# Zeroing, c's loads, windows and output transposes rearranged in a three-stage fusion kernel

## The chip, the cores and the metric

The kernel runs on one core of one Trainium2 chip. The metric is the device time of one execution in microseconds (us). PE is TensorE, DVE is VectorE, ACT is ScalarE, POOL is GpSimd, SP is SyncE, which here only issues DMA transfers.

## The reference, cut to what matters

Four sequences (batches) of 768 tokens with 192 features are built from image pixels and text embeddings. Each then goes through four transformer layers with 12 heads of 16 features, a small feed-forward block with a norm, one more attention with relative positions, and a mixture of experts. A layer mixes two attentions:

```python
s1 = 1.0 - jnp.einsum('bhld,bhrd->bhlr', c, c) / denom + eye      # cosine of c with itself
p1 = jax.nn.softmax(s1, axis=-1)
s2 = jnp.einsum('bhld,bhrd->bhlr', q, k) * scale
p = BETA * p1 + (1.0 - BETA) * jax.nn.softmax(s2, axis=-1)
ctx = jnp.einsum('bhlr,bhrd->bhld', p, v)
attn_out = layer_norm(ctx @ Wo[i] + bo[i] + x, g1[i], b1[i])
h = jax.nn.gelu(attn_out @ Wi[i] + bi[i], approximate=False)
x = layer_norm(h @ Wo2[i] + bo2[i] + attn_out, g2[i], b2[i])
```

The last attention ("tail") adds to its scores a term that depends on the clipped distance of the tokens: beyond 16 tokens to either side it is a constant per query and side.

## The kernel before, in words

Three programs follow one another: `embed` builds the tokens, `layers` does all attention, `experts` the mixture. The change is in `layers` alone.

**Phases.** Two batches are in work at a time, in two slots. In each phase one slot is in attention while the other does its dense work (projections, norms, feed-forward). `PHASES` lists them: P (dense work alone), then twice A0, B, A, B, A, B, A, B3, AT, BT, then Z (dense work alone). A0 to B3 are the sixteen layer phases, of 144 units each; AT and BT are the four tail phases, of 72 units each. A unit is the score matmuls of two heads for one block of 128 keys and one half of the queries (PE L906), and its exponential on ACT (L1108). Every second unit is followed by the products with v (L920). Twelve units make a run (four heads, one half): its sum is copied out of PSUM to OS by DVE (L1286, event `evac`), transposed back by PE (L966, event `norm`) and divided by DVE.

**Order.** `Stream.ordered` writes all events of all engines in one list, and every engine takes its own events from it in that order. A phase is a list of steps, one unit to a step. The dense items are laid over the steps: an item has a cost, a `gap` moves the place on by so many steps, and the rate is cost / (DENSE_END - gaps), so that they end at the step `DENSE_END` of the phase. A third list of a phase holds events at fixed steps; negative steps lie in the phase before. Steps that are empty at the end of a phase's list are dropped.

**Maxima.** Before the dot product's softmax the kernel finds each row's maximum: 144 jobs a phase, each one score matmul into one of three PSUM banks (L937, in a tail a second one that adds the window, L944) and a reduction by DVE (L1265, in a tail L1262). The three banks also take all dense products and the output transposes. When the 48 jobs of a group of four heads are done, DVE forms their negative (L1214, L1225), PE transposes it, and SP writes it to the scratch MD or RD and reads it back as rows of AQ (`biasdma`); the group's first dot product waits for those rows. In a tail 64 jobs, the lead, come before the first unit.

**Windows.** For the tail each head's relative scores near the diagonal go through the scratch XD, which must be zero elsewhere: SP writes 33 columns of each row (L1612) and reads them back skewed into a window of 128 x 6 x 192 a head (L1607, event `win`). Twelve windows have two places for four heads: DW0, and CLR, which in the layer phases holds c. DVE corrects each window with the constant of the right side (L1234, event `fix`, six operations of 128x192 a head). `win` and the first `fix` events have fixed steps; the later ones stand in `FIX_AT` at a job's number. XD is zeroed once: ACT issues twelve transfers (L1657) at its first event after P.

**c.** A layer phase begins with c's runs. Event `ldc` loads the groups of c into CLR (SP, L1532 in `load`); in `pre_items` the loads stand behind the stores of c (L1545, L1546). In BT they wait until 48 units' scores are done, since CLR holds windows. `ldq` loads q and k (AQ, AK) for the maxima.

**Tail biases.** `addb` adds the output bias to X on POOL (L1501); DVE's evacuations of `yo` (L1299) and `wo` (L1429) wait for it. `ln_r` is the norm's reciprocal root on POOL (L1489, L1452 to L1458), between DVE's statistics (`ln_s`, `ln_a`) and its scaling (`ln_g` L1354, `ln_h` L1362).

## Time and profile before

| | us |
|---|---|
| three runs | 5476.94 (median), 5473.2, 5484.48 |
| profiled execution | 5469.53 |
| its span | 5467.7 |
| PE busy in the span | 4566.2 |
| DVE busy | 2858.4 |
| ACT busy | 2369.8 |
| POOL busy | 951.6 |

The profile is of one execution. Busy times overlap. In rows of waits the three numbers are the total in us, how many, and the longest; in rows of a timeline the bracket holds the idle time of the engine just before the row and what ended it. PEclk is the clock that TensorE was granted, as a share of 2.4 GHz; its two levels are 1.0 and 0.5 (1.2 GHz).

### The profile page before, as it was taken

Reading aid. Unit: us, or ns where it says so; the run is one execution under the profiler, and the core shown is the slowest. Engines: PE = TensorE matmul, PEld = TensorE weight load, DVE = VectorE, ACT = ScalarE, POOL = GpSimd, SP = SyncE. Lnnn points to the kernel's source line nnn. Section 1 sums busy time; section 2 is a strip of 40 time slices with the busy share of each in tenths; the row PEclk is TensorE's granted clock in tenths of the full one; section 3 lists DMA queues with packets and bytes.
Section 4 is the critical chain, followed back from the end, with each engine's and each line's share of the span. In section 5 each row is a group of like instructions: output and inputs, shape, how many; then the busy total and the mean of one; then the engine's idle time right before and its main releaser. Section 6 shows DMA issues by size and latency. Waiting matters only on the chain. (4 is left out here: it accounts for less than half of the span.)

```text
span 5467.7 us, 73023 instructions
## 1 busy us (share of the span) xinstructions
PE 4566.2 (84%) x28170; PEld 1960.0 (36%) x28170; DVE 2858.4 (52%) x7033; ACT 2369.8 (43%) x3133; POOL 951.6 (17%) x1599
## 2 busy tenths in 40 slices
PE   1388899888988889997889889988898899884885
PEld 1123333333333344543333333333333354432553
DVE  2266565565565655453655656556556664542112
ACT  0265656656656532222556565665665413021110
POOL 4120211212202020111112021121220202021111
PEclk9699999999999998877999999999999889686997
DMA  4610202202102031301121030230221302212342
GB/s 135 249 55 19 66 23 65 66 15 72 49 21 83 6 75 39 85 27 46 35 69 49 20 84 7 60 86 1 66 63 28 75 20 53 55 58 72 95 109 72
DMA packets 241375, 324.45 MB, mean 59 GB/s; under 512 B 66263, under 2 KB 220995, under 8 KB 237712
## 3 DMA queue, kind: packets, MB, share of 16 engines
q1 hardware_dynamic: 230080, 279.03, 18.6%
q10 hardware_dynamic: 4816, 31.88, 1.5%
q0 software_dynamic: 6144, 9.02, 0.8%
q8 instruction: 216, 3.54, 0.3%
q14 instruction: 119, 0.97, 0.1%
HBM read 187.38 MB, written 136.84 MB: 59 GB/s over the span
## 5 line engine op out<-in xcount | busy, mean ns | idle before, releaser
L1108 ACT ACTIVATE E<-PS 128x768 f32<-128x768 f32 x2592 | 2027.0, 810 | 1979.1 <-PE PS L906 1449.8
L1265 DVE TENSOR_REDUCE MX<-PS 128x1 f32<-128x384 f32 x2304 | 1186.4, 549 | 599.0 <-PE PS L937 591.3
L920 PE MATMUL PS<-E,VV 128*32 128x384 f32 x10368 | 1154.1, 517 | 1.2 <-ACT E L1108 0.6
L937 PE MATMUL PS<-AK,AQ 64*128 64x384 f16 x2880 | 772.0, 350 | 182.7 <-DVE MX L1265 96.0
L906 PE MATMUL PS<-AQ,AK 64*128 64x384 f16 x2880 | 495.7, 343 | 75.0 <-DMA AQ<-scratch_RD 47.6
L1489 POOL TENSOR_SCALAR NEWTON<-MV 128x6 f32<-128x6 f32 x54 | 12.9, 239 | 2800.7 <-DVE MV L1332 2800.7
L906 PE MATMUL PS<-CLR 64*128 64x384 f16 x2304 | 393.9, 338 | 78.6 <-DMA CLR<-scratch_PDI 66.3
L1262 DVE TENSOR_REDUCE MX<-PS 128x3 f32<-128x384 f32 x576 | 304.0, 553 | 249.5 <-PE PS L944 180.8
L906 PEld LDWEIGHTS PS<-AQ,AK 64*128 64x128 f16 x2880 | 139.1, 94 | 719.4 <-issue 352.4
L937 PEld LDWEIGHTS PS<-AK,AQ 64*128 64x128 f16 x2880 | 235.4, 97 | 405.4 <-DVE MX L1265 183.5
L1286 DVE COPY OS<-PS 128x384 f32<-128x384 f32 x216 | 119.7, 554 | 443.4 <-PE PS L920 441.8
L1000 PE MATMUL PS<-XT,Wi 96*128 96x384 f32 x768 | 325.1, 525 | 24.4 <-DVE F L1307 14.5
L920 PEld LDWEIGHTS PS<-E,VV 128*32 128x32 f32 x10368 | 209.1, 110 | 375.6 <-issue 363.4
L906 PEld LDWEIGHTS PS<-CLR 64*128 64x128 f16 x2304 | 110.9, 93 | 582.0 <-ACT E L1108 267.5
L1475 POOL TENSOR_SCALAR SQT<-F,AB 96x768 f32<-96x768 f32 x84 | 185.3, 2206 | 513.0 <-DVE AB L1444 405.0
L1000 PE MATMUL PS<-XT,Wqkcv 96*96 96x384 f32 x544 | 235.9, 519 | 30.4 <-DVE MX L1265 27.1
L1132 ACT ACTIVATE XT<-PS 96x384 f32<-96x384 f32 x134 | 65.1, 487 | 356.0 <-PE PS L979 354.9
L1873 PE MATMUL PSX<-xgT,w 96*128 96x460 f32 x512 | 205.0, 559 | 17.0 <-ACT xgT L1833 17.0
L989 PE MATMUL PS<-Wqkcv,XT 96*128 96x192 f32 x816 | 195.3, 367 | 13.3 <-DVE MX L1265 5.9
L966 PE MATMUL PS<-idf,OS 128*128 128x128 f32 x648 | 120.6, 297 | 96.1 <-DVE MX L1265 43.5
L1000 PEld LDWEIGHTS PS<-XT,Wi 96*128 96x128 f32 x768 | 122.0, 188 | 145.7 <-issue 68.0
L944 PE MATMUL PS<-DW,idf 128*128 128x160 f32 (+2 forms) x512 | 172.6, 428 | 0.0
(203 smaller groups left out, 4984.6 us busy)
## 6 DMA issues: line engine op xcount, KB each, us to landing
scratch_PDI<-PARTS SPq DMA_DIRECT2D x220, 288.0 KB, 3.9
CLR<-scratch_PDI SPq DMA_DIRECT2D x136, 192.0 KB, 3.6
scratch_XD<-DW ACTq DMA_DIRECT2D x12, 1914.0 KB, 30.8
DW<-scratch_XD SPq DMA_DIRECT2D x32, 576.0 KB, 6.7
AK<-scratch_PDI SPq DMA_DIRECT2D x80, 192.0 KB, 3.5
AQ<-scratch_PDI SPq DMA_DIRECT2D x80, 192.0 KB, 3.8
CLR<-scratch_PDI SPq DMA_DIRECT2D x136, 96.0 KB, 2.5
w<-in_W SPq DMA_DIRECT2D x16, 768.0 KB, 5.7
```

The lines of the kernel that those rows point to most:

```text
L906: last = v.eng.matmul(PS[:, slot + par, 0:HALF], keys[rows(par), pair, kt * P:(kt + 1) * P], queries[rows(par), pair, half * HALF:(half + ...
L920: last = v.eng.matmul(PS[32 * j:32 * j + 32, AVB, 0:HALF], VV[:, v.attn, kt, (g * G + j) * (DH + 1):(g * G + j) * (DH + 1) + 32], half_of( ...
L937: last = v.eng.matmul(out, AQ[rows(par), pair, qt * P:(qt + 1) * P], AK[rows(par), pair, half * HALF:(half + 1) * HALF], start=True, stop= ...
L944: last = v.eng.matmul(out[:, k0 - half * HALF:k1 - half * HALF], idf[:], window(2 * pair + par)[:, qt, x0:x0 + k1 - k0], start=False, stop ...
L966: last = v.eng.transpose(PS[:, bank, t * P:(t + 1) * P], OS[:, run % 2, t * P:(t + 1) * P], idf[:])
L989: last = v.eng.matmul(PS[:, bank, (t % 2) * 256:(t % 2) * 256 + D], XT[:, c, t * P:(t + 1) * P], weights[:, c, :], start=(c == 0), stop=(c ...
L1000: last = v.eng.matmul(out, weights[:, c, :], half_of(XT[:, c, :], half), start=(c == 0), stop=(c == 1))
L1108: v.inc(v.eng.activation(halves(exp_tile(u)), src, ACT.Exp, bias=bias, scale=scale), "e_act")
L1262: v.inc(dve.tensor_reduce(MX6[:, qt, h, 3 * half:3 * half + 3], src.rearrange("p (t s) -> p t s", t=3), AX.X, ALU.max), "max_dve")
L1265: v.inc(dve.tensor_reduce(MX[:, half, h * NT + qt:h * NT + qt + 1], src, AX.X, ALU.max), "max_dve")
L1475: v.link(pool.tensor_scalar(spread, ftile(v, o, m), by, None, ALU.mult), "pool_step")
L1873: last = pe.matmul(PS[:, 2 + 2 * (q % 2) + half, 0:CAP], w1[:, u, c, half * HID + jj * P:half * HID + (jj + 1) * P], xgT[:, u % 2, c, :], ...
```

## The change

- **Zeroing.** The twelve transfers are no longer issued by ACT in one row, but by SP, four in each of the phases 2, 3 and 4, at the steps 20, 50, 80 and 110. SP waits for the memsets (`const_ready`) before its first event.
- **A0** begins with seven empty steps, and its post items are those of a tail: bias, transposes of CTX and the products `wo` stand together before the first unit.
- **BT.** The windows of group 1 now go to DW0, those of groups 0 and 2 to CLR (in AT it is as before). So `win 0` is loaded ahead of the phase and `win 1` at its start. The loads of c move from the dense items to step 112, the end of the phase, and wait for all 72 units.
- **Corrections.** Heads 8 and 9 stay on DVE; the other ten go to POOL, as one multiplication into a new tile BAND and one addition for each two of the six blocks, each operation waiting for the one before. The first four heads stand eleven steps ahead of AT and seven ahead of BT, the next four at the jobs 8 and 24, the last ones at 96 and 97.
- **Transposes.** A run's `norm` stands four steps behind its last product, not two.
- **Gaps.** In every norm the gap around the reciprocal root grows from 3.2 to 4.2 and the spaces from 0.6 to 0.8 steps; the gaps ahead of the post items grow by one (layers) or two (tails). The tails' lead has eight empty steps in front, not six. `DENSE_END` stays.

```diff
-def norm_items(stage, shifted, space=0.6):
+def norm_items(stage, shifted, space=0.8):
-    yield from (item(0, "ln_a", stage), item(0, "ln_r", stage), gap(3.2))
+    yield from (item(0, "ln_a", stage), item(0, "ln_r", stage), gap(4.2))
...
-        yield from (gap(4), *begun_items("bo", "yo"), gap(2))
+        yield from (gap(6), *begun_items("bo", "yo"), gap(2))
     else:
-        yield gap(3)
+        yield gap(4)
...
-FIX_AT = {32: 2, 56: 3, 96: 4, 104: 5}
+FIX_AT = {8: 2, 24: 3, 96: 4, 97: 5}
+FIX_DVE = (8, 9)
...
-    return attention_steps(runs, [0] * 6 + [2] * 32,
+    return attention_steps(runs, [0] * 8 + [2] * 32,
...
-    for u in range(2 * len(blocks) + 4):
+    for u in range(2 * len(blocks) + 6):
...
-                norms.append((u + 2, (run, kind, g, half)))
+                norms.append((u + 4, (run, kind, g, half)))
...
-FIX = [(n, "fix", h) for h, n in enumerate((0, 0, 3, 5))]
+XZ = 12
+FIX = [(0, "fix", h) for h in range(G)]
...
-    "A0": (layer_steps(), [*tail_post_items(1, False), *start_items(1), *pre_items(1, 2, True, True)], LOADS),
+    "A0": ([()] * 7 + layer_steps(), [*tail_post_items(1, True), *start_items(1), *pre_items(1, 2, True, True)], LOADS),
...
-           [(-14, "win", 0), (-14, "win", 1), *[(-8 + n, *fix) for n, *fix in FIX], *LOADS]),
-    "BT": (tail_steps(), [*tail_post_items(0, True), *start_items(0), *pre_items(0, 2, True, False)],
-           [(-10, "win", 1), (0, "ldq", 0), (0, "win", 0), *LOADS[1:], *[(5 + n, *fix) for n, *fix in FIX]]),
+           [(-14, "win", 0), (-14, "win", 1), *[(-11 + n, *fix) for n, *fix in FIX], *LOADS]),
+    "BT": (tail_steps(), [*tail_post_items(0, True), *start_items(0), *pre_items(0, 2, False, False)],
+           [(-10, "win", 0), *[(-7 + n, *fix) for n, *fix in FIX], *LOADS[0:1], (0, "win", 1), *LOADS[1:],
+            *[(112, "ldc", g) for g in range(NG)]]),
...
+            for k in range(XZ // 3 if 2 <= i < 5 else 0):
+                place[20 + 30 * k].append((i, "xz", XZ // 3 * (i - 2) + k))
...
+        def window(v, h):
+
+            return (DW1 if (h // G == 1) != (v.kind == "BT") else DW0[:])[:, h % G]
...
+        def pool_fix(v, h):
+
+            pool = v.eng
+            w = window(v, h)
+            v.wait_ge(f"win_in{h}", 16, "bs_dve", 0)
+            for t in range(0, NT, 2):
+                v.link(pool.tensor_tensor(BAND[:], MASK[:].unsqueeze(1).broadcast_to([P, 2, WIN]),
+                                          RE[:, v.attn, t:t + 2, h:h + 1].broadcast_to([P, 2, WIN]), ALU.mult),
+                       "pool_step")
+                ins = pool.tensor_tensor(w[:, t:t + 2], w[:, t:t + 2], BAND[:], ALU.add)
+                if t + 2 < NT:
+                    v.link(ins, "pool_step")
+            v.inc(ins, "fix_pool")
...
-                read = () if v.attn is None else ("sc_ps", 48 if v.tail else 24 * (g + 1))
+                read = () if v.attn is None else ("sc_ps", 72 if v.tail else 24 * (g + 1))
...
-                    v.wait_ge("sc_ps", {"AT": (-72 * 4, -72), "BT": (0, -24)}[v.kind][g], "xd_w0", 0, "xd_w1", 0, "xd_w2", 0)
+                    v.wait_ge("sc_ps", {"AT": (-72 * 4, -72), "BT": (-24, 0)}[v.kind][g], "xd_w0", 0, "xd_w1", 0, "xd_w2", 0)
```

## Rows read from the trace of the kernel before

**Rows 1.** Page, part 1: busy us, share of the span, instructions.
```profile
PE 4566.2 (84%) x28170; PEld 1960.0 (36%) x28170; DVE 2858.4 (52%) x7033; ACT 2369.8 (43%) x3133; POOL 951.6 (17%) x1599
```

**Rows 2.** Waits of PE, whole span: total us, times, longest.
```profile
PE PS L906 <- DMA AQ<-scratch_RD: 47.6, 2, 24.0
...
PE PS L966 <- DVE MX L1265: 43.5, 58, 2.0
...
PE PS L966 <- DVE OS L1286: 33.6, 34, 5.6
```

**Rows 3.** Timeline of PE, start of the first A0: start, us, [idle before].
```profile
208.53 0.82 PE L906 MATMUL PS<-CLR 64*128 64x384 f16 x4 [66.31 <-DMA CLR<-scratch_PDI]
...
228.13 0.50 PE L937 MATMUL PS<-AK,AQ 64*128 64x384 f16 x1 [9.16 <-DMA AQ<-scratch_PDI]
```

**Rows 4.** Timeline of ACT and its queue, end of P.
```profile
138.64 16.41 ACTq L1657 DMA_DIRECT2D scratch_XD<-DW  x11
```

**Rows 5.** Four windows: length, busy us by engine, PEclk, DMA share, GB/s.
```profile
140.00:210.00 70.00, 3.10 (x20) 2.12 (x18) 1.34 (x3) 0.93 (x2) 12.28 (x10) 0.54 0.98 384
1289.00:1507.00 218.00, 195.34 (x1322) 72.60 (x1319) 129.40 (x312) 127.57 (x166) 39.77 (x66) 0.96 0.15 42
2289.10:2391.50 102.40, 94.53 (x296) 50.65 (x296) 61.39 (x158) 5.19 (x8) 7.75 (x30) 0.50 0.10 27
2534.80:2565.60 30.80, 11.47 (x44) 6.01 (x44) 1.12 (x2) 1.62 (x2) 0.00 (x0) 0.50 0.41 121
```

**Rows 6.** Timeline of SP's queue, end of P.
```profile
188.72 5.08 SPq L1532 DMA_DIRECT2D CLR<-scratch_PDI  x4
```

**Rows 7.** Timeline of SP's queue in the first BT.
```profile
2529.82 2.53 SPq L1532 DMA_DIRECT2D CLR<-scratch_PDI  x4
...
2551.39 1.29 SPq L1566 DMA_DIRECT2D AQ<-scratch_RD  x4
```

**Rows 8.** Waits of PE in the units of the first BT (2372 to 2600).
```profile
PE PS L906 <- DMA AQ<-scratch_RD: 23.6, 1, 23.6
PE PS L937 <- DVE MX L1262: 7.0, 2, 6.7
```

**Rows 9.** Timeline of DVE in the first BT, two corrections of two heads each.
```profile
2451.48 4.04 DVE L1234 SCALAR_TENSOR_TENSOR DW<-MASK,RE,DW 128x192 f32<-128x192 f32 x12
...
2462.35 8.29 DVE L1234 SCALAR_TENSOR_TENSOR DW<-MASK,RE,DW 128x192 f32<-128x192 f32 x12
```

**Rows 10.** Groups of POOL, whole span: count, busy us, mean ns, idle before.
```profile
L1475 POOL TENSOR_SCALAR SQT<-F,AB 96x768 f32<-96x768 f32 x84 | 185.3, 2206 | 513.0 <-DVE AB L1444 405.0 <-ACT F L1147 89.0 <-DMA scratch_PDI<-PARTS 12.3
...
L1501 POOL TENSOR_TENSOR XX<-XX,brow 128x384 f32<-128x384 f32 x48 | 46.6, 998 | 0.0
...
L1510 POOL TENSOR_TENSOR SQT<-T 128x384 f32<-128x384 f32 x51 | 42.1, 826 | 449.0 <-DVE T L1377 449.0
```

**Rows 11.** Timeline of DVE, start of the first AT.
```profile
1960.33 4.04 DVE L1234 SCALAR_TENSOR_TENSOR DW<-MASK,RE,DW 128x192 f32<-128x192 f32 x12 [2.07 <-DMA DW<-scratch_XD]
...
1976.39 0.56 DVE L1299 TENSOR_TENSOR T<-PS,XX 128x384 f32<-128x384 f32 x1 [1.52 <-PE PS L989]
```

**Rows 12.** Waits of PE in the lead of the first AT (1964 to 2074).
```profile
PE PS L937 <- DVE MX L1262: 7.1, 7, 3.9
...
PE PS L1000 <- DVE MX L1262: 2.7, 2, 2.4
```

**Rows 13.** Timeline of DVE, start of the first BT.
```profile
2282.54 0.56 DVE L1429 TENSOR_TENSOR XX<-PS,XX 128x384 f32<-128x384 f32 x1 [2.56 <-PE PS L989]
```

**Rows 14.** Waits of PE in the lead of the first BT (2274 to 2372).
```profile
PE PS L937 <- DVE MX L1262: 6.0, 7, 1.9
PE PS L937 <- issue: 4.6, 1, 4.6
```

**Rows 15.** Timeline of DVE in a layer phase, first norm.
```profile
1098.12 0.74 DVE L1354 SCALAR_TENSOR_TENSOR A<-T,MV,brow 128x192 f32<-128x192 f32 x2 [1.74 <-POOL SD L1458]
```

**Rows 16.** Timeline of PE in the same stretch.
```profile
1099.39 0.33 PE L937 MATMUL PS<-AK,AQ 64*128 64x384 f16 x1 [1.43 <-DVE MX L1265]
```

More of the change, by code:

```diff
@@ L254, in tail_post_items @@
     if tail:
-        yield from (gap(4), *begun_items("out", "wo"), gap(2))
+        yield from (gap(6), *begun_items("out", "wo"), gap(2))
     else:
-        yield gap(3)
+        yield gap(4)
         for pair in range(3):
@@ L520 @@
                "ge": (("gelu_act", 1),), "hx": (("hx_dve", 1),), "xx": (("xx_dve", 1),), "bs": (("bs_dve", 1),),
-               "ln_a": (("lnv_dve", 1),), "ln_r": (("lnr_pool", 1),), "fix": (("fix_dve", 1),),
+               "ln_a": (("lnv_dve", 1),), "ln_r": (("lnr_pool", 1),),
                "negmax": (("neg_dve", 1),), "ct": (("chh_act", 1),), "cm": (("cm_pool", 1),),
@@ L543, in count @@
             self.add(i, "ab_dve", 1)
+        elif name == "fix":
+            self.add(i, "fix_dve" if x[0] in FIX_DVE else "fix_pool", 1)
         elif name == "store":
@@ L741, in layers @@
         NEWTON = sb("NEWTON", [P, 4, 2 * NT, HB], F32)
+        BAND = sb("BAND", [P, 2, WIN], F32)
         NORM2 = sb("NORM2", [P, 2 * NT, HB], F32)
@@ L753, in layers @@
         DW1 = CLR[:].rearrange("p a h t -> p (a h t)").bitcast(F32).rearrange("p (h t x) -> p h t x", h=G, t=NT)
-        window = lambda h: (DW1 if h // G == 1 else DW0[:])[:, h % G]
+        def window(v, h):
+            return (DW1 if (h // G == 1) != (v.kind == "BT") else DW0[:])[:, h % G]
         VROW = H * (DH + 1) + DH - 1
@@ L817, in layers @@
         xd_zero = sem("xd_zero")
-        XZ = 12
         XZW = 2 * S * H * XL // (XZ * P)
@@ L909, in pe_scores @@
                 for par in range(2):
-                    last = rel_window(v, window(2 * pair + par), kt, half, slot + par) or last
+                    last = rel_window(v, window(v, 2 * pair + par), kt, half, slot + par) or last
             v.inc(last, "sc_ps")
@@ L934, in pe_max @@
             if v.tail and i % (4 * NT) == 0:
-                v.wait_ge("fix_dve", 2 * pair + 2)
+                v.wait_ge("fix_dve", 2) if pair == 4 else v.wait_ge("fix_pool", 2 * pair + 2 - 2 * (pair > 4))
             out = PS[:, v.bank(use), 0:HALF]
@@ L944, in pe_max @@
                     last = v.eng.matmul(out[:, k0 - half * HALF:k1 - half * HALF], idf[:],
-                                        window(2 * pair + par)[:, qt, x0:x0 + k1 - k0], start=False, stop=True,
+                                        window(v, 2 * pair + par)[:, qt, x0:x0 + k1 - k0], start=False, stop=True,
                                         skip_group_check=True)
@@ L1228, in fix_window @@
         def fix_window(v, h):
-            w = window(h)
+            w = window(v, h)
             v.wait_ge(f"win_in{h}", 16)
@@ L1266, in dve_event @@
                           "max_dve")
-            elif event == "fix":
+            elif event == "fix" and x[0] in FIX_DVE:
                 fix_window(v, *x)
@@ L1479, in pool_split @@
                 v.inc(pool.tensor_tensor(low, spread, high, ALU.subtract), "split_pool")
+        def pool_fix(v, h):
+            pool = v.eng
+            w = window(v, h)
+            v.wait_ge(f"win_in{h}", 16, "bs_dve", 0)
[7 more added lines that the diff above has]
+            v.inc(ins, "fix_pool")
         def pool_event(v, event, x):
@@ L1504, in pool_event @@
                 pool_split(v, state, *x)
+            elif event == "fix" and x[0] not in FIX_DVE:
+                v.wait_ge("fix_pool", x[0] - 2 * (x[0] > FIX_DVE[0]))
+                pool_fix(v, x[0])
             elif event == "cs":
@@ L1606, in sp_event @@
                                   [[H * XL - 1, P], [P * H * XL, NT], [1, WIN]])
-                    v.inc(sp.dma_start(window(h), src), f"win_in{h}", 16)
+                    v.inc(sp.dma_start(window(v, h), src), f"win_in{h}", 16)
             elif event == "xd":
@@ L1631, in sp_event @@
                 load_first(sp, lambda ins: v.inc(ins, "w_first", 16), v.phase.first)
+            elif event == "xz":
+                k, = x
+                sp.dma_start(XD.rearrange("s t h x -> (s t h x)").rearrange("(i p x) -> i p x", i=XZ, p=P)[k],
+                             DW0[:].rearrange("p h t x -> p (h t x)")[:, 0:XZW]).then_inc(xd_zero, 16)
             elif event == "w_rest":
@@ L1651, in _ @@
                 act.wait_ge(const_ready, 1)
-                zeroed = False
                 for i, event, *x in STREAM.events:
-                    if i and not zeroed:
-                        zeroed = True
-                        for k in range(XZ):
-                            act.dma_start(XD.rearrange("s t h x -> (s t h x)").rearrange("(i p x) -> i p x", i=XZ, p=P)[k],
-                                          DW0[:].rearrange("p h t x -> p (h t x)")[:, 0:XZW]).then_inc(xd_zero, 16)
                     act_event(at[i], event, x)
@@ L1691, in _ @@
                 sp.wait_ge(blk_in, 16 * 16)
+                sp.wait_ge(const_ready, 1)
                 for i, event, *x in STREAM.events:
```

## The prediction

> **What bounds the kernel now.** I read the slices of the page first, then the waits of TensorE over the whole span, then each long wait in the timeline. TensorE is busy for 84% of the span [rows 1], so a step saves time only where it closes one of TensorE's gaps. Three gaps are single and long: 66.3 us before the first score matmul of the first A0, 9.2 us ten units later, and twice 24 us (47.6 in all) for rows read back from scratch RD [rows 2, 3]. The others are many and short, most of them where TensorE stands before a PSUM bank that VectorE has not emptied.
>
> The sum is made against the profiled execution (5469.5 us, span 5467.7). It stands 7.4 us under the median of 5476.9; I carry the difference over to the median.
>
> **Zeroing spread (first A0).** ScalarE issues eleven of the twelve zeroing transfers in one row at 138.6 [rows 4]. From 140 to 210 the transfers run at 384 GB/s with the DMA engines 98% busy, TensorE idles, and its clock is 0.54 on average, its lower level of 1.2 GHz nearly throughout [rows 5]. In that crowd c's stores and loads stand: SyncE can issue the four loads of c's first group only at 188.7 [rows 6], and the scores start at 208.5 [rows 3]. After the change nothing but the stores themselves lies before these loads. The four stores of c's first half can be issued at 141 to 143 (their operands are ready), land some 4 us later by the page's medians (3.9 us), the four loads go out at 146.5 and land at 151 or 152. Meanwhile TensorE does the twelve transposes and 24 matmuls of the tail's begun items, which now stand before the units: about 2.8 + 5.3 us from 142.2 on, to about 151. The first exponential so starts at 153, not 209: 56 us. The loads for the maxima (9.16 us waited [rows 3]) land at about 168 by the same counting, TensorE comes to them at 163.5: 4.5 us still waited, 4.7 gained. The 7.5 us of work done ahead then is missing from the phase. Sum **-68**; bounds -55 (c's loads 10 us later, and 3 more waited for the maxima) and -78 (no wait left at all).
>
> The transfers themselves go to SyncE's queue in the phases 2 to 4, one each at steps 20, 50, 80 and 110. Queued behind one is what SyncE issues next; at 384 GB/s its 1.96 MB take 5.1 us [rows 5]. The rows of maxima that go through scratch at units 43, 75 and 107 are needed at units 72, 96 and 120, 13 units of 1.5 us at the least later; c's stores in these phases come after step 90 and their loads are needed at the next phase. So they are covered: **0**, bounds 0 and 12 x 5 = +60 if the cover is gone each time. The new wait of SyncE for the constants costs nothing: they are ready before the loads it already waits for.
>
> **c's loads of BT.** In BT SyncE reaches the first load of c, which waits until 48 units' scores are done, and behind it in the queue stand the stores and the rows of the third group's maxima, which unit 48 itself needs. The load goes out at 2529.8, the rows are read back only at 2551.4 [rows 7], TensorE waits 23.6 us [rows 8], 24.0 in the other BT. AT has no such load and no such wait. Moved to step 112, behind the whole phase, the loads free the rows: **-47.6**. TensorE comes back at the lower clock, 0.50 until 2565.6, with 11.5 us of work in it [rows 5], which costs 5.7 at half speed: twice, **-11**. Bounds -40 and -65.
>
> What the loads cost at their new place: they need all 72 units' scores, so they go out when the next phase begins, sixteen of them ahead of the sixteen for the maxima, some 10 us of issuing. A0 now has seven empty steps and the begun items first (CTX's transposes, 24 matmuls), about 10 us, so c's first group (four loads, landed 6 us after the start) is not late. What stands open is that the evacuation, the transposes and the copies before them no longer have units beside them: **+4** once (bounds 0 and +12). In the second BT nothing follows but the tail: 0.
>
> **Windows corrected on GpSimd.** VectorE takes 4.04 us for two heads [rows 9]; GpSimd is to take six operations of 128x384 a head. Its multiplication of this size takes 0.83 us, its addition with a broadcast operand 1.00 [rows 10]; with the semaphore between them 0.98 an operation, 5.9 us a head, 23.5 for four (bounds 21.8 and 26). They come at eleven steps (AT) and seven (BT) ahead of the phase, and GpSimd's bias additions to X now stand behind them in its queue; before, those were long done.
> AT: the first window lands at 1960.3; 23.5 + 1.0 later, at 1984.9, the first addition lets VectorE evacuate yo, which it did at 1976.4 [rows 11]: +8.5, of which I take **+7.5**, since the evacuations then follow without gaps. What goes is VectorE's stop of 4 us for heads 4 and 5 and again for 6 and 7 in the lead: TensorE's waits of 3.9 and 2.4 us [rows 12], **-6.3**.
> BT: the windows of group 0 now go to CLR and land at about 2263, so GpSimd is done at 2286.6 and the first addition at 2287.6, 5 us after VectorE's old evacuation at 2282.5 [rows 13]; but the old phase then waited 4.6 us for its first windows [rows 14], so the first job starts 1.6 earlier. Of the 6.0 us of bank waits [rows 14] 5 go with the corrections of heads 2 to 7. At job 104 VectorE's correction took 8.29 instead of 4.04 us [rows 9], and TensorE waited 6.7 [rows 8]; heads 10 and 11 leave VectorE, 8 and 9 will now be slowed by them, -2.7.
>
> Here the trace speaks against the change, too: those 8.29 us lie where GpSimd was busy with its splits without a break, so both slow each other. The correction of heads 4 and 5 on GpSimd starts where VectorE begins the twelve two-input operations of the first norm: +3 for each of the four phases, by half the 4.25 us lost in that row rounded up; bounds 0 and +8.
> The Trainium skill says why (SBUF — State Buffer, Who interferes with whom): a VectorE instruction with two inputs in SBUF and a GpSimd instruction that reads SBUF exclude each other for the whole instruction. By that rule each of the twelve would stand behind one GpSimd operation, 11 us in place of my 3, and the sum would be some 32 us higher; the row shows 0.35 each, and I go by the row.
>
> The wider gaps have a price in AT alone. Its dense list holds 52.7 of cost and 74.7 of gaps, to be done by step 94; the gaps become 89.5, so the matmuls are packed into 4.5 steps, not 19. TensorE's work is the same, but some 16 jobs of the lead stand without matmuls between them, and stretches of that kind run at the lower clock: 0.50 over the lead of BT, 102 us [rows 5]. 64 jobs there make 1.6 us a job, at most half of it lost: 0 to +13, I take **+5**.
> Together AT +9.2, BT -6.3, each twice: **+6**.
>
> **Transposes two units later, wider gaps: the sixteen layer phases.** TensorE waits 33.6 us for VectorE's copy OS [rows 2]. 10 of them are the starts of AT, and at each of the other 18 starts of a phase the wait of 0.75 stays (empty steps are dropped, so the last transposes of a phase do not move): 10 us are left to gain. The 43.5 us that the same line waits for a bank [rows 2] I leave: the place two units on has the same number of jobs before it. **-10**, bounds 0 and -45.
> In a norm VectorE stands 1.74 us for GpSimd's reciprocal root, and TensorE behind it 1.43 and, right after, more [rows 15, 16]. The gap grows from 3.2 to 4.2 steps of about 1.3 us, which covers the 1.74, and the normalising operations get 0.8 in place of 0.6 steps each. I take the 1.74 for two norms in each of sixteen phases: **-56**; bounds 0 (another bank wait takes its place) and -110 (the whole wait of 3.5).
> The clock: a layer phase has 0.96 on average [rows 5], 8% of 218 us at the lower level, 8.7 us lost a phase. I count nothing back; bounds 0 and -139.
>
> Sum: -68 - 59 + 4 + 6 - 10 - 56 = -183 us; 5476.9 - 183 = **5294 us**.
>
> **Rivals.**
> 1. The clock follows the closed gaps. For it: the lower level appears right behind the waits in the norms. Against: pure maxima run at it without long waits. Half of the 139 and half of the 43.5 come on top: 5202.
> 2. The layer phases stay. For it: banks are what TensorE waits for on most rows, and moved waits show up elsewhere. The 66 return, and AT loses 10 more each: 5380.
> 3. The BT wait stays in another form: the rows of maxima stand behind a store that waits for GpSimd, now busier by 12 us there. Then 59 return: 5353. Against: GpSimd's splits end 40 us before.
> 4. Slower: GpSimd's operation costs far more than 0.98 us, with a broadcast scalar and VectorE against it. Its splits take 2.2 us over twice the size [rows 10]. At 3 us a head takes 18.5, four 74: AT +51 and BT +57 above my sum, and heads 10 and 11 (37 us where 16 are free) +21 in each of four phases: +300, 5594. It decides from about 2.2 us an operation on, where the 183 are used up.
>
> **How the numbers follow.** My forecast 0.50, rival 1 0.18, rival 2 0.19, rival 3 0.07, rival 4 0.05, none of these 0.01. The range 5190 to 5385 takes in rivals 1 to 3 and leaves out rival 4 and the far ends of the clock and the zeroing. Within 0.2% (11 us) counts as no change, about what a measurement of this kernel tells apart: 0.02. Faster 0.93, slower 0.05.
>
> **What would show it.** The first exponential near 153; no wait for AQ from RD in BT; four heads corrected in about 23.5 us on GpSimd and the first yo of AT about 8 us later against the last score of B3; layer phases of 213 to 215 in place of 218 us; SD no longer releasing VectorE. Wrong would be: a correction of over 2 us an operation, waits behind the zeroing in phases 2 to 4, or layer phases unchanged.

## The result and the profile after

The changed kernel takes 5240.98 us (median of four runs, 5231.41 to 5255.44), the kernel before 5475.07 beside it: a ratio of 0.957 (95% interval 0.955 to 0.960), or 234 us less. The forecast was 5294, the range 5190 to 5385: right in direction and inside the range, 53 us too high. The profiled execution, the fastest of the four, took 5231.41 us; its span of 5229.2 is 238.5 shorter than that of before.

Part 1 of the page [rows 1] shows the same 28170 matmuls in less time, and ten of twelve corrections on GpSimd:

```profile
PE 4521.0 (86%) x28170; PEld 1956.5 (37%) x28170; DVE 2787.3 (53%) x6793; ACT 2371.5 (45%) x3133; POOL 1169.9 (22%) x1839
```

In the waits of TensorE over the whole span (total us, times, longest) the row for AQ from scratch RD is gone [rows 2], the waits of the output transposes, now L977, have fallen from 43.5 and 33.6. Two new ones are there: the products with v, now L931, wait for VectorE's copy OS (no such row before), and twice some 12 us are waited for T.

```profile
PE PS L931 <- DVE OS L1297: 44.6, 46, 1.4
PE PS L977 <- DVE MX L1276: 38.7, 76, 0.9
...
PE PS L948 <- DVE T L1310: 23.6, 2, 12.3
...
PE PS L977 <- DVE OS L1297: 15.0, 20, 0.8
```

TensorE's timeline (start, us, idle before) at the first A0 answers to [rows 3]: the scores start 55 us earlier, and the maxima still wait for their loads.

```profile
153.83 0.82 PE L917 MATMUL PS<-CLR 64*128 64x384 f16 x4 [5.44 <-DMA CLR<-scratch_PDI]
...
174.62 0.50 PE L948 MATMUL PS<-AK,AQ 64*128 64x384 f16 x1 [11.45 <-DMA AQ<-scratch_PDI]
```

Windows (columns as in [rows 5]) of the first AT lead, the first BT and two layer phases:

```profile
1859.81:1976.51 116.70, 97.17 (x355) 57.74 (x355) 65.96 (x147) 8.76 (x9) 52.18 (x79) 0.70 0.24 66
...
2266.28:2441.98 175.70, 172.45 (x1113) 82.42 (x1111) 73.55 (x145) 63.57 (x84) 42.24 (x47) 0.99 0.13 39
...
2836.32:3050.60 214.28, 195.07 (x1322) 73.34 (x1322) 128.16 (x312) 127.86 (x168) 39.65 (x66) 0.97 0.19 55
3050.60:3263.00 212.40, 193.41 (x1322) 73.05 (x1322) 128.03 (x312) 127.88 (x168) 39.65 (x66) 0.98 0.15 43
```

BT has shrunk from 226.6 to 175.7 us, and its granted clock risen from 0.82 to 0.99. Two windows of the kernel before, the same BT and, in it, the stretch behind the correction at job 104:

```profile
2372.87:2599.50 226.63, 195.04 (x1115) 91.15 (x1118) 75.99 (x157) 63.71 (x84) 31.31 (x35) 0.82 0.14 41
...
2466.60:2500.70 34.10, 29.30 (x94) 11.01 (x94) 17.79 (x33) 5.14 (x8) 3.02 (x3) 0.50 0.13 39
```

GpSimd's groups (count, busy, mean ns) give the price of a correction [rows 10]:

```profile
L1498 POOL TENSOR_TENSOR BAND<-MASK,RE 128x384 f32<-128x384 f32 x120 | 104.4, 870 | 160.1 <-DMA CLR<-scratch_XD 80.0 <-DMA DW<-scratch_XD 71.7
...
L1501 POOL TENSOR_TENSOR CLR<-CLR,BAND 128x384 f32<-128x384 f32 x60 | 59.9, 999 | 4.7
```

At the start of the first AT, VectorE's evacuation of yo stands behind the bias additions, which stand behind four heads' corrections; in BT likewise, for a shorter time. These rows answer to [rows 11] and [rows 13]:

```profile
1880.79 0.56 DVE L1310 TENSOR_TENSOR T<-PS,XX 128x384 f32<-128x384 f32 x1 [14.73 <-POOL XX L1526]
...
2187.37 0.56 DVE L1440 TENSOR_TENSOR XX<-PS,XX 128x384 f32<-128x384 f32 x1 [4.54 <-POOL XX L1526]
```

The stages, taken from the starts of ACT's exponentials E<-PS in each trace (2592, 144 a layer phase, 72 a tail phase), in us. Where two numbers stand they are the two halves of the program. The forecast is the sum's share of each stage.

| stage | before | after | change | forecast |
|---|---|---|---|---|
| start to first exponential, and first A0 | 209.1 + 203.0 | 154.4 + 185.8 | -71.9 | -72 |
| twelve phases A, B, mean of one | 218.7 | 213.6 | -60.7 in all | -49.5 |
| B3 and AT lead | 350.0, 351.1 | 355.4, 361.8 | +16.1 | +10.2 |
| AT units | 200.7, 202.6 | 201.0, 198.3 | -4.0 | 0 |
| BT lead | 98.2, 96.7 | 88.8, 89.3 | -16.8 | -13.2 |
| BT units | 226.6, 219.1 | 175.7, 179.4 | -90.6 | -58 |
| stretch before the second A0, and it | 191.4 | 9.2 + 170.3 | -11.9 | 0 |
| after the last unit | 495.1 | 496.5 | +1.4 | 0 |

### The profile page after: what moved, and what is told of

The parts are those of the page before. It is cut to its first block and busy times, and to the rows that moved or that the text cites. A ratio compares the mean times of both kernels' runs of the same rounds, so it can differ in the third digit from the quotient of the medians.

```text
span 5229.2 us, 72891 instructions
## 1 busy us (share of the span) xinstructions
PE 4521.0 (86%) x28170; PEld 1956.5 (37%) x28170; DVE 2787.3 (53%) x6793; ACT 2371.5 (45%) x3133; POOL 1169.9 (22%) x1839
## 5 line engine op out<-in xcount | busy, mean ns | idle before, releaser
L931 PE MATMUL PS<-E,VV 128*32 128x384 f32 x10368 | 1144.8, 514 | 51.5 <-DVE OS L1297 44.6
L948 PE MATMUL PS<-AK,AQ 64*128 64x384 f16 x2880 | 780.8, 350 | 174.4 <-DVE MX L1276 86.1
L917 PE MATMUL PS<-AQ,AK 64*128 64x384 f16 x2880 | 485.0, 338 | 19.1 <-ACT E L1119 17.7
L931 PEld LDWEIGHTS PS<-E,VV 128*32 128x32 f32 x10368 | 207.8, 109 | 436.0 <-issue 347.5
L1000 PE MATMUL PS<-Wqkcv,XT 96*128 96x192 f32 x816 | 184.0, 351 | 6.8 <-DVE MX L1276 4.4
L977 PE MATMUL PS<-idf,OS 128*128 128x128 f32 x648 | 126.5, 307 | 56.9 <-DVE MX L1276 38.7
L1000 PEld LDWEIGHTS PS<-Wqkcv,XT 96*128 96x128 f32 x816 | 130.3, 192 | 47.2 <-issue 39.6
```

The lines of the kernel that those rows point to most:

```text
L917: last = v.eng.matmul(PS[:, slot + par, 0:HALF], keys[rows(par), pair, kt * P:(kt + 1) * P], queries[rows(par), pair, half * HALF:(half + ...
L931: last = v.eng.matmul(PS[32 * j:32 * j + 32, AVB, 0:HALF], VV[:, v.attn, kt, (g * G + j) * (DH + 1):(g * G + j) * (DH + 1) + 32], half_of( ...
L948: last = v.eng.matmul(out, AQ[rows(par), pair, qt * P:(qt + 1) * P], AK[rows(par), pair, half * HALF:(half + 1) * HALF], start=True, stop= ...
L977: last = v.eng.transpose(PS[:, bank, t * P:(t + 1) * P], OS[:, run % 2, t * P:(t + 1) * P], idf[:])
L1000: last = v.eng.matmul(PS[:, bank, (t % 2) * 256:(t % 2) * 256 + D], XT[:, c, t * P:(t + 1) * P], weights[:, c, :], start=(c == 0), stop=(c ...
```

## The experiments

Ratios are to runs of the kernel before on the same chip. The stages come from one profiled execution each.

**only_ldc**: the kernel before with c's loads of BT moved, nothing else.

```diff
-    "BT": (tail_steps(), [*tail_post_items(0, True), *start_items(0), *pre_items(0, 2, True, False)],
+    "BT": (tail_steps(), [*tail_post_items(0, True), *start_items(0), *pre_items(0, 2, False, False)],
...
+            *[(112, "ldc", g) for g in range(NG)]]),
...
-                read = () if v.attn is None else ("sc_ps", 48 if v.tail else 24 * (g + 1))
+                read = () if v.attn is None else ("sc_ps", 72 if v.tail else 24 * (g + 1))
```

> The kernel before, with one edit: c's loads of the next phase stand at step 112 of BT and wait for all 72 units. Theory of the prediction: both waits for AQ<-scratch_RD (23.6 and 24.0 us) go and with each the 5.7 us of half clock right behind it, -59; A0 has no empty steps here, so its first scores wait some 8 us for c's loads: total -51 us against the kernel before (about 5424 on a scale where that is 5475). In this theory the half clock in BT ahead of the wait (2466 to 2501 in the profile before) stays, so the two BTs shrink from 226.6 and 219.1 us by about 30 each. Rival (the wait is the root of all of BT's half clock): the granted clock of BT rises from 0.82 and 0.85 to 0.95 or more, and BT shrinks by 40 to 50 us each, total about -75.

Measured: 0.993 (0.990 to 0.995), -41 us. Both BTs take 197.9 us, 28.8 and 21.2 less, which is the prediction's 29 for the first and less for the second; the clock of BT is 0.87, not 0.95. So the wait is not the root of all half clock there. What follows BT is dearer than the 8 us expected; TensorE's wait in front of the second A0:

```profile
PE PS L907 <- DMA CLR<-scratch_PDI: 16.1, 1, 16.1
```

Some 10 of these 16 us are the order in SyncE's queue: here the sixteen loads for the maxima go out first, from 2583.57 on, and c's behind them. In the changed kernel and its variants c's go first. SyncE's rows in this kernel and in a0_back (below), whose BTs end at 2584.4 and 2475.2:

```profile
2593.86 10.27 SPq L1533 DMA_DIRECT2D CLR<-scratch_PDI  x16
```

```profile
2474.40 10.37 SPq L1560 DMA_DIRECT2D CLR<-scratch_PDI  x16
```

**fix_dve**: the changed kernel with all corrections on VectorE (in BT the first four stay seven steps ahead of the phase; the counts that TensorE waits for, not shown, go with the edit, here and in dve_last4).

```diff
-FIX_AT = {8: 2, 24: 3, 96: 4, 97: 5}
-FIX_DVE = (8, 9)
+FIX_AT = {32: 2, 56: 3, 96: 4, 104: 5}
+FIX_DVE = tuple(range(12))
...
-FIX = [(0, "fix", h) for h in range(G)]
+FIX = [(n, "fix", h) for h, n in enumerate((0, 0, 3, 5))]
...
-           [(-14, "win", 0), (-14, "win", 1), *[(-11 + n, *fix) for n, *fix in FIX], *LOADS]),
+           [(-14, "win", 0), (-14, "win", 1), *[(-8 + n, *fix) for n, *fix in FIX], *LOADS]),
```

> The changed kernel with all twelve corrections back on VectorE, at the jobs and distances of the kernel before; zeroing, c's loads, transposes and gaps as changed. Theory of the prediction: moving the corrections to GpSimd cost 9.2 us in each AT lead and gained 6.3 in each BT, so undoing them makes the changed kernel 6 us faster (ratio to before about 0.956). Rival (after the result): VectorE's corrections, with GpSimd's splits against them, hold up the jobs in BT and its clock; undone, the ATs' leads get 9 to 12 us shorter each, but the BT units and their lead get longer by 9 (lead) and some 20 (units, clock back to about 0.85) each: the changed kernel gets about 35 us slower (ratio about 0.964).

Measured: 0.960 (0.956 to 0.963) against 0.957 and 0.956 of the changed kernel, whose intervals overlap with it: the total alone does not decide. The stages do. Both BTs take 201.8 and 201.7 us; over twelve BTs of the changed kernel and of variants that leave BT alone they take 172.9 to 192.2, 181 on average. The windows of the first BT show two 30 us stretches in which TensorE is granted half its clock:

```profile
2350.00:2380.00 30.00, 23.80 (x75) 9.47 (x76) 17.07 (x31) 3.72 (x6) 4.42 (x3) 0.53 0.23 69
2380.00:2410.00 30.00, 29.78 (x100) 11.82 (x97) 11.55 (x23) 6.03 (x9) 7.52 (x6) 0.51 0.00 1
```

Against that the BT lead is shorter (86.1; the changed kernel has 88.8 to 93.0). B3 with the AT lead (356.9 and 356.8) lies within the 355.4 to 361.8 of the changed kernel's two profiles. The rival holds in BT units alone; the AT lead's 9 to 12 us do not show.

**gaps_back** and **norm_u2**: the changed kernel with the norm's old gaps (first diff), and with the old distance of the transposes (second).

```diff
-def norm_items(stage, shifted, space=0.8):
+def norm_items(stage, shifted, space=0.6):
...
-    yield from (item(0, "ln_a", stage), item(0, "ln_r", stage), gap(4.2))
+    yield from (item(0, "ln_a", stage), item(0, "ln_r", stage), gap(3.2))
```

```diff
-                norms.append((u + 4, (run, kind, g, half)))
+                norms.append((u + 2, (run, kind, g, half)))
```

> The changed kernel with the norm's gaps as before (0.6 and 3.2); transposes four units behind. Theory of the prediction: the wider gaps are worth 1.74 us for each of two norms in sixteen phases, so each steady layer phase grows by 3.5 us from 212.4 to 214.3 to about 217, SD L1469 releases VectorE again with some 1.7 us, total about +56 against the changed kernel (ratio about 0.967). Rival (the transposes did it): phases stay within 1 us of 213.4 on average, total within 10 us of the changed kernel (0.957).

> The changed kernel with the transposes of a run two units behind its last product, as before; the wider gaps stay. Theory of the prediction: the move is worth 10 us over 16 phases, so a steady layer phase grows by about 0.6 us, waits of TensorE for OS in the phases by some 10 us (ratio about 0.959). Rival (the transposes did it): a steady phase goes back by 4 us to 217.5, total +60 (ratio about 0.968). A third: both edits are worth more together than apart, then neither kernel alone loses what the phases gained (5 us each).

Measured: 0.974 (0.971 to 0.977) and 0.963 (0.960 to 0.967). With the kernel before as the fourth cell, the mean of the twelve A and B phases is:

| | two units behind | four units behind |
|---|---|---|
| old gaps | 218.7 (before) | 219.7 (gaps_back) |
| wider gaps | 214.7 (norm_u2) | 213.6 (changed) |

The wider gaps are worth 4.0 us a phase with the old transposes, so "the transposes did it" does not hold. The other cells say less. gaps_back keeps the wider gap ahead of the post items, so that its 1.0 over the kernel before is not that of the transposes alone; and whether the parts simply add up stays open, as that gap was not tried apart. The 1.1 between norm_u2 and the changed kernel is not shown: eight profiles of kernels with the changed gaps and transposes have means from 213.5 to 215.0. What the later transposes do is to move waits. TensorE's over the whole span of norm_u2, where the products with v have no row for OS:

```profile
PE PS L977 <- DVE MX L1276: 91.9, 100, 2.0
PE PS L977 <- DVE OS L1297: 36.4, 46, 1.0
```

In the changed kernel these are 38.7 and 15.0, and the products with v wait 44.6: of 75 us that go, 45 come back at another place. Outside these phases, without the wider gaps B3 with the AT lead took 368.3 and 374.9 (355.4 to 365.7 in the changed kernel, zero_act and a0_back). Without the later transposes BT took 183.9 and 190.3 with 8 us of TensorE idle in place of 1 to 4; in time that is within the 172.9 to 192.2 above. VectorE's waits for SD in two layer phases, of before (3010.13 to 3447.75), of the changed kernel (2836.32 to 3263) and of gaps_back (2902.8 to 3342.3):

```profile
DVE A L1354 <- POOL SD L1458: 3.5, 2, 1.7
DVE XX L1354 <- POOL SD L1458: 1.7, 2, 0.8
```

```profile
DVE A L1365 <- POOL SD L1469: 2.5, 2, 1.3
```

```profile
DVE A L1365 <- POOL SD L1469: 4.4, 2, 2.2
DVE XX L1365 <- POOL SD L1469: 1.7, 2, 0.9
```

The wait shrinks from 2.6 to 1.3 us a phase; one of 1.3 us stays in each.

**after_again**: the changed kernel once more.

> The changed kernel once more, beside the next ones on the same chip. Expected 0.957 of the kernel before, within 0.003; phases within 2 us of those of the first profile; it says which differences of a phase are the kernel's and which come and go with the execution.

Measured: 0.956 (0.953 to 0.959); its profiled execution has a span of 5272.9, 44 us over the first. The 2 us expected of a phase do not hold: two of its A and B phases took 224.1 and 221.3, one BT 192.1. TensorE's idle time in them is no longer than in the others. What comes and goes is the clock (last section).

**zero_act**: zeroing on ScalarE's queue in one row, as before.

```diff
-            for k in range(XZ // 3 if 2 <= i < 5 else 0):
-                place[20 + 30 * k].append((i, "xz", XZ // 3 * (i - 2) + k))
...
+                    if i and not zeroed:
+                        zeroed = True
+                        for k in range(XZ):
+                            act.dma_start(XD.rearrange("s t h x -> (s t h x)").rearrange("(i p x) -> i p x", i=XZ, p=P)[k],
+                                          DW0[:].rearrange("p h t x -> p (h t x)")[:, 0:XZW]).then_inc(xd_zero, 16)
```

> The changed kernel with the twelve zeroing transfers issued by ScalarE in one row after P, as before. Theory of the prediction: c's first loads are late again, the first exponential goes from 154 back to about 209 us (+55), the first A0 keeps its 185.8 us (its begun items stand before the units now), the phases 2 to 4 get no faster because the transfers on SyncE's queue cost nothing there: total +55. Rival: the spread transfers do cost something, then the phases 2 to 4 (212.5, 215.0, 214.4) shrink by 1 to 5 us each and the total is under +50.

Measured: 0.968 (0.965 to 0.971) beside 0.956: some +60 us by the medians. The first exponential comes at 206.8, +53.8; phases 2 to 4 take 213.2, 212.4 and 215.1, no faster than with the transfers beside them (212.5, 215.0, 214.4 in the first profile of the changed kernel, 212.4, 214.3, 212.5 in after_again). The rest of the 60 is within the intervals. The wait is the one of [rows 3], with the begun products in the midst of it:

```profile
153.40 7.54 PE L998 MATMUL PS<-WoutT,XT 96*128 96x192 f32 x24 [11.67 <-ACT XT L1141]
206.25 0.82 PE L915 MATMUL PS<-CLR 64*128 64x384 f16 x4 [45.31 <-DMA CLR<-scratch_PDI]
```

**a0_back**: A0 without empty steps and begun items.

```diff
-    "A0": ([()] * 7 + layer_steps(), [*tail_post_items(1, True), *start_items(1), *pre_items(1, 2, True, True)], LOADS),
+    "A0": (layer_steps(), [*tail_post_items(1, False), *start_items(1), *pre_items(1, 2, True, True)], LOADS),
```

> The changed kernel with A0 as before: no empty steps, and the output bias, CTX's transposes and the products wo inside the units. Theory of the prediction (7.5 us of work done under the wait for c in the first A0; in the second the loads of c become visible, 8 us, against 4 saved): about +12. Rival (after the result: the second A0 lost 21 us where a steady layer phase lost 5, and with c's loads moved alone the wait in front of A0 is 16.5 us): the first A0 grows from 185.8 to about 198 and starts at the same 154; the stretch between BT and the second A0 grows from 9.2 to 16.5, and that A0 from 170.3 to about 188: total +35 to +40.

Measured: 0.967 (0.965 to 0.970), some +54 us by the medians. The first A0 takes 212.3 (185.3 in after_again), the second 5.6 + 201.0 (9.2 + 170.3): more than either theory, and more than before the change (203.0 and 191.4). The second with the stretch before it has a clock of 0.91, where the changed kernel has 0.99. The windows of a0_back and of the changed kernel:

```profile
2475.20:2682.00 206.80, 174.14 (x1228) 60.36 (x1228) 120.51 (x285) 119.78 (x164) 36.78 (x63) 0.91 0.25 68
```

```profile
2442.00:2621.60 179.60, 160.19 (x1228) 56.99 (x1228) 115.07 (x285) 118.93 (x163) 36.74 (x63) 0.99 0.28 78
```

Of the 27 us between them 14 are TensorE busy for longer with the same matmuls, 13 are idle; c's wait is the smaller part (5.1 us here). Why A0 without its beginning became dearer than in the kernel before was not tried apart.

**addb_ahead**: GpSimd's bias additions ahead of AT's corrections.

```diff
-    for pair in range(3):
+    for pair in range(0 if ahead else 3):
         yield item(0, "addb", what, pair)
...
-           [(-14, "win", 0), (-14, "win", 1), *[(-11 + n, *fix) for n, *fix in FIX], *LOADS]),
+           [(-14, "win", 0), (-14, "win", 1), *[(-13, "addb", "bo", pair) for pair in range(3)], *[(-11 + n, *fix) for n, *fix in FIX], *LOADS]),
```

> The changed kernel with the bias additions to X for AT (three operations of GpSimd) put at step -13, ahead of the corrections in GpSimd's queue, for the phases AT alone. Theory: TensorE's wait of 11.3 and 12.3 us for T L1310 at the start of the AT leads is nothing but VectorE standing behind those three additions, so both leads shrink by 11 to 12 us (116.7 and 122.2 to about 105 and 110): total -23. Rival: the additions were only the last of several things that come late there (windows corrected, norm behind it); then the same stretch waits for the corrections before its first jobs (MX or the windows) and the leads shrink by under 5.

Measured: 0.952 (0.950 to 0.954) beside 0.956 (0.953 to 0.959), some -26 us by the medians, though the intervals touch. The wait for T is gone; but B3 with its lead shrinks by 7.7 and 7.8 us against after_again, not 11 to 12, as the next wait stands behind it (the other 10 us of the total are in no stage that the edit touches):

```profile
1880.00 0.50 PE L948 MATMUL PS<-AK,AQ 64*128 64x384 f16 x1 [8.29 <-DMA AQ<-scratch_PDI]
```

**dve_last4** and **dve_last4_split**: heads 10 and 11 corrected by VectorE too (first diff); in the second kernel one by one, with FIX_AT naming heads, not pairs (second).

```diff
-FIX_AT = {8: 2, 24: 3, 96: 4, 97: 5}
-FIX_DVE = (8, 9)
+FIX_AT = {8: 2, 24: 3, 96: 4, 104: 5}
+FIX_DVE = (8, 9, 10, 11)
```

```diff
-FIX_AT = {8: 2, 24: 3, 96: 4, 104: 5}
+FIX_AT = {8: (4, 5), 24: (6, 7), 96: (8, 9), 104: (10,), 112: (11,)}
```

> The changed kernel with heads 10 and 11 corrected by VectorE too, at job 104 as before; nothing else. Theory (one long stop of VectorE makes BT slow): the four last corrections on VectorE come as one of about 4 us at job 96 and one of about 8.5 at job 104, against GpSimd's splits; TensorE waits 7 us for MX there and then runs some 60 us at a granted clock of 0.5; each BT takes 197 to 203 us (172.9 to 192.2 in the executions of the changed kernel and its variants), total +30 to +40 if both BTs were at 176 to 182 else. Theory of the prediction (job 104 costs its wait alone): BT +3 to +7 each, total about +10. AT units within 3 us either way.

> As the kernel with heads 8 to 11 on VectorE, but the correction of heads 10 and 11 in two halves, at the jobs 104 and 112. If the length of a single stop decides: each half is 4.3 us at most, TensorE waits 2 to 3 us twice or less, the clock of BT stays at 0.95 or more and BT at 176 to 185 us. If VectorE's total of work there decides: the same 7 us of waits in two pieces, a half-clock stretch again and BT at 195 or more.

Measured: 0.962 (0.959 to 0.965) and 0.957 (0.953 to 0.961); BT 195.4 twice (just under the 197 expected), and 182.0 and 182.1. The last correction in VectorE's timeline of the first BT, TensorE's waits in that BT, and three windows from the stop on, with the stop in one piece (dve_last4):

```profile
2353.67 8.69 DVE L1245 SCALAR_TENSOR_TENSOR CLR<-MASK,RE,CLR 128x192 f32<-128x192 f32 x12
```

```profile
PE PS L948 <- DVE MX L1273: 8.0, 4, 7.1
```

```profile
2351.30:2371.30 20.00, 12.86 (x58) 6.39 (x61) 16.42 (x28) 3.36 (x5) 9.55 (x6) 0.69 0.16 47
2371.30:2391.30 20.00, 19.36 (x80) 7.02 (x72) 9.38 (x19) 4.52 (x6) 0.00 (x0) 0.71 0.19 57
2391.30:2411.30 20.00, 19.73 (x76) 8.51 (x76) 7.99 (x17) 3.98 (x6) 7.51 (x6) 0.57 0.04 11
```

The same three views with the stop in two (dve_last4_split):

```profile
2345.71 4.76 DVE L1244 SCALAR_TENSOR_TENSOR CLR<-MASK,RE,CLR 128x192 f32<-128x192 f32 x6
...
2359.05 2.05 DVE L1244 SCALAR_TENSOR_TENSOR CLR<-MASK,RE,CLR 128x192 f32<-128x192 f32 x6
```

```profile
PE PS L947 <- DVE MX L1272: 4.3, 5, 3.2
```

```profile
2343.40:2363.40 20.00, 16.57 (x77) 7.46 (x76) 16.41 (x32) 4.61 (x7) 9.54 (x6) 0.74 0.35 102
2363.40:2383.40 20.00, 19.27 (x94) 7.95 (x93) 10.47 (x21) 5.46 (x8) 3.68 (x3) 0.91 0.01 3
2383.40:2403.40 20.00, 19.66 (x138) 10.79 (x138) 9.19 (x22) 5.84 (x8) 3.84 (x4) 1.00 0.31 89
```

Split in two, the correction takes about half of the wait and 13 us of each BT away. In these BTs TensorE is granted 1.2 GHz for 41 us with the stop in one piece and for 14 with the stop in two; half of the difference, an estimate of what the lower clock costs, is the 13 us.

That the length of the stop decides is not shown. The second half also stands eight jobs later and meets less of GpSimd's work (4.76 + 2.05 us in all, not 8.69). And the changed kernel has a longer stop of its own, at job 96, for which TensorE hardly waits. Its row in the first BT, of 175.7 us, and TensorE's longest row of waits in that BT:

```profile
2332.80 9.31 DVE L1245 SCALAR_TENSOR_TENSOR CLR<-MASK,RE,CLR 128x192 f32<-128x192 f32 x12
```

```profile
PE PS L948 <- DVE MX L1273: 1.6, 5, 0.5
```

In ten of the twelve BTs named under fix_dve this stop takes 8.6 to 10.6 us, and no wait of TensorE in the twelve is over 2.1. So where a stop stands, or that it follows another one within 15 us as in dve_last4, matters, not its length alone; these two were not tried apart.

**begun_all**: with addb_ahead's edit, A0's beginning in every layer phase.

```diff
-    "B": (layer_steps(), [*post_items(0, False, False), *pre_items(0, 2, True, False)], LOADS),
+    "B": ([()] * 7 + layer_steps(), [*post_items(0, False, True), *pre_items(0, 2, True, False)], LOADS),
```

A and B3 likewise.

> The changed kernel with the GpSimd additions ahead of AT's corrections (as in the earlier run of that), and with A0's new beginning given to all layer phases: seven empty steps, then bias, CTX's transposes and the six products yo at once, before the first unit. Theory (what made the second A0 faster by 12 us with its 9.2 us front is this beginning: no products to be fitted between units): each of the twelve A, B phases takes 9 us in front and 17 to 20 less in the units, 205 to 208 in all against 213.7; total some -80 against the run with the additions ahead (ratio about 0.937). Rival: in A0 the front is covered by the wait for c's loads, which the other phases do not have (c is loaded early there), so the 9 us are paid in full: phases of 213 to 220, ratio 0.952 to 0.965.

Measured: 0.960 (0.958 to 0.963), slower than addb_ahead. A and B with the stretch ahead take 218.3 on average: the rival. The units shrink by only 5 us for 9.4 in front, of which TensorE works 7.3:

```profile
2849.20:2858.60 9.40, 7.34 (x51) 5.66 (x51) 4.17 (x10) 0.99 (x3) 0.00 (x0) 1.00 0.75 195
```

B3 with stretch and AT lead, however, takes 339.6 twice, 13 less than in addb_ahead.

**best**: addb_ahead's edit, that beginning in B3 alone, and the corrections of dve_last4_split.

> The changed kernel with three parts that the runs so far speak for: GpSimd's bias additions ahead of AT's corrections; A0's beginning (seven empty steps, bias, transposes and products yo at once) in B3 alone; heads 8 to 11 corrected by VectorE, heads 10 and 11 one by one at the jobs 104 and 112. From their phases: -24 for the additions, -13 for each B3 with its AT lead, -4 for each AT and its following lead each, nothing for BT on average: about -65 against the changed kernel, ratio about 0.945. If the parts take the same waits from each other (the AT lead is in two of them): 0.950.

Measured: 5210.55 us, 0.950 (0.948 to 0.952): faster than the kernel before and the changed one, but the smaller of the expected gains. B3 with its lead takes 347.1 and 347.4, not 339.6; BT 182.0 twice, without the longer ones seen elsewhere. Its interval overlaps with addb_ahead's, so that what the two other parts add is not shown.

## Why the prediction was right, and where it fell short

- **Zeroing.** The wait before the first exponential: right, 154.4 (153 forecast). That the transfers cost nothing on SyncE's queue is shown by zero_act. That the whole came to -72 as counted is luck: the loads for the maxima landed later (11.45 us waited, not 4.5), and A0's beginning made up for it, worth 27 us in a0_back where 7.5 were counted.
- **c's loads of BT.** The wait went and with it half clock; alone this was worth 28.8 and 21.2 us in BT (29.3 each forecast). The loads' price at their new place (+4, at most 12): without A0's beginning TensorE waits 5.1 us for them in a0_back; the 16.1 of only_ldc stand for another order of loads.
- **The correction at job 104.** This step failed. The prediction put "-2.7" on it, and nothing on the clock behind it. The BT units gave 90.6 us, not 58; 50.0 of them come with c's loads alone (only_ldc). Putting heads 10 and 11 back at job 104 (dve_last4) costs 14 us a BT against the average of 181, putting all back (fix_dve) some 20. The half-clock stretch from that stop on stood in the profile of before (0.50 from 2466.6 to 2500.7, ahead of the wait for RD) and was not priced. Part of the 90.6 is luck: with BTs of 181 it would be 83.
- **GpSimd's corrections.** The first four heads of the first AT took 23.6 us (1856.05 to 1879.69), 23.5 forecast: right, and rival 4 fell. VectorE's evacuation of yo stood behind them as said, 21.0 us after the last exponential of B3 in place of 12.2: B3 and the AT leads grew by 16.1 instead of 10.2. The cause of that part is shown by addb_ahead.
- **Contention.** The price came near, the reading of the row did not hold. VectorE's operations on A (L1365, L1373, 96 each) went from a mean of 409 to 459 ns: 9.6 us in all, 12 taken. The prediction took the mean loss of 0.35 us an operation at job 104 [rows 9] as a slowing of each. Shortest, median and longest operation (ns), of that row in the kernel before and of the two lines of the norm in the first AT lead after, show two kinds:

```profile
L1234 DVE SCALAR_TENSOR_TENSOR DW<-MASK,RE,DW x12: 404/406/1805, 2462.4 to 2470.2; 128x192 f32<-128x192 f32 x12
```

```profile
L1365 DVE SCALAR_TENSOR_TENSOR A<-T,MV,brow x6: 401/954/1148, 1895.4 to 1900.9; 128x192 f32<-128x192 f32 x6
L1373 DVE SCALAR_TENSOR_TENSOR A<-A,SD,brow x6: 399/978/1146, 1902.7 to 1907.2; 128x192 f32<-128x192 f32 x6
```

Four of the twelve in the lead took 0.40 to 0.41 us, as before, and eight 0.93 to 1.15. Each of the eight ended some 0.2 us after the GpSimd operation that it had met, as in this pair (start, us):

```profile
1898.74 0.98 DVE L1365 SCALAR_TENSOR_TENSOR A<-T,MV,brow 128x192 f32<-128x192 f32 x1
```

```profile
1898.68 0.83 POOL L1498 TENSOR_TENSOR BAND<-MASK,RE 128x384 f32<-128x384 f32 x1
```

The rule of the Trainium skill (SBUF — State Buffer, Who interferes with whom) says that a VectorE instruction with two inputs in SBUF and a GpSimd instruction that reads SBUF exclude each other for the whole instruction. For these pairs the trace agrees with it. For one of before it does not: beside GpSimd's TENSOR_SCALAR of 2.42 us, in the correction at job 104, five of six operations of VectorE took 0.41 us:

```profile
2464.74 2.42 POOL L1475 TENSOR_SCALAR SQT<-F,AB 96x768 f32<-96x768 f32 x1 [0.20 <-POOL PARTS L1479]
```

```profile
L1234 DVE SCALAR_TENSOR_TENSOR DW<-MASK,RE,DW x6: 405/406/1054, 2464.7 to 2467.0; 128x192 f32<-128x192 f32 x6
```

The 11 us a phase that the prediction worked out from it did not come, as only eight of twelve were held, for 0.6 us each: 4.8 us in each AT lead, nothing in BT.
- **Layer phases.** Near in size (5.1 us a phase measured, 4.1 forecast; 11 us over the twelve), not in the waits. The wider gaps gave 4.0 us a phase (3.5 forecast), but VectorE's wait for SD, which was to go, gave 1.3 of it and one stays in each phase. TensorE's idle time in a phase fell from 22.7 [rows 5] to 19.2 and 19.0; which waits made the rest was not tried apart. The -10 for the later transposes left out that the products with v would come to wait for OS (44.6 us); what the transposes are worth is open. Rival 2 fell, though its "moved waits show up elsewhere" was right there.
- **The second A0.** +4 for c's loads less the usual 4 a phase was forecast; -11.9 came. a0_back shows the beginning to be worth 27 us in each A0 of the changed kernel; 7.5 were counted in the first and nothing in the second. This term was mis-sized.
- **The clock elsewhere** was counted at nothing; in the A and B phases PEclk rose from 0.96 to 0.97 and 0.98, which lies inside their 5.1. Rival 1's full 92 did not come. The total lies nearer to its 5202 than to 5294, but not for its reason: it put the gain into the layer phases, some 6 us each beyond the forecast, where 1 us came.

Together the 55 us between -183 and -238.5 in the profiled executions: BT units 32.6, second A0 11.9, A and B phases 11.2, AT units 4.0, BT leads 3.6, less 5.9 at B3 with the AT leads and 1.4 at the end.

## What to carry to other kernels

A wait of some 7 us at the bottleneck is to be priced with the stretch of lower TensorE clock that comes with it: look at the granted clock there. What a stop of an engine beside it costs depends on more than its length: 8.7 us at one job cost a wait of 7.1, 9.3 us eight jobs earlier next to nothing. A mean over operations can hide two kinds of them; look at the shortest and the longest. And of every wait that goes, look whether it comes back at another line, as the one for OS did. Parts that share a phase are to be tried together as well as apart: A0's beginning was worth 27 us in the changed kernel, and the same beginning in all layer phases lost.

## What the hardware showed that was not expected

TensorE's clock also fell without a wait that the profile shows. In after_again's first BT, TensorE waited 0.2 us in all from 2281.6 to 2380, and then was granted 1.2 GHz, part of the first of these windows and all of the second:

```profile
2353.70:2377.70 24.00, 24.00 (x122) 10.87 (x122) 14.68 (x30) 7.80 (x11) 18.67 (x17) 0.83 0.29 87
2377.70:2401.70 24.00, 23.77 (x71) 9.01 (x69) 9.29 (x17) 3.70 (x5) 0.00 (x0) 0.50 0.00 1
```

This BT took 192.1 us with 1.2 us of idle, where the first profile's took 175.7 with 3.2; the first BT of addb_ahead fell in the same way and took as long. The Trainium skill (TensorE: Matmul & The Clock Gate, HAM oscillation — how this bites in real kernels) lays repeated falls to waits. dve_last4 agrees (7.1 us waited, 0.69 and 0.71 in the windows from there on); after_again does not. In the units of the eight BTs with a wait of 6.7 to 7.1 us for MX (before, only_ldc, fix_dve, dve_last4) the clock was at 1.2 GHz for 14 to 58 us from that wait on, the stretch at RD left out. In the twelve BTs without it, the first units left out, it was so for 48 us in two, 21 in one and 0 to 10 in nine. So the fall comes with the wait each time, and without it now and then. [rows 5] had a stretch without long waits already, the lead of BT at 0.50 for 102 us. It fits with this that executions of the changed kernel are further apart (5231 to 5275) than those of before beside them (5470 to 5494); what makes the clock fall there is open.
